# P V gathered in two blocks instead of four, the softmax sums in a place of their own, maxima 18 tiles ahead

## What was changed

The gathers take four key chunks instead of two: chunks 0 to 3 behind unit 22 of their half, chunks 4 to 7 behind unit 3 of the next. The sums of the half before stand behind unit 12 (before unit 13), apart from both gathers. The tiles of maxima run 18 ahead of the half instead of 14. ScalarE still copies the gathered output behind its exp of unit 3.

```diff
         LAG = 5
-        AHEAD = 14
-        BLOCKS = 4
+        AHEAD = 18
+        BLOCKS = 2
         PER = U // BLOCKS
+        GATHER_BEHIND = (22, 3)
         CHUNKS = KC // BLOCKS
-        GATHER_AT = 4
-        BEFORE_SUMS = U - 16 + GATHER_AT
+        BEFORE_SUMS = 13
         ADDED = 6
         A = HG * (ADDED - 1)
-        RAW_AT = GATHER_AT - 1
+        RAW_AT = GATHER_BEHIND[1]
...
                     for e in fills_at(n, u):
                         fill(e)
-                    if u % PER == GATHER_AT - 1:
-                        if u >= PER:
-                            gather(n, u // PER - 1)
-                        elif n > 0:
-                            gather(n - 1, BLOCKS - 1)
+                    if u == GATHER_BEHIND[0]:
+                        gather(n, 0)
+                    if u == GATHER_BEHIND[1] and n > 0:
+                        gather(n - 1, 1)
                     if u == BEFORE_SUMS - 1 and n > 0:
                         make_sums(n - 1)
             gather(NH - 1, BLOCKS - 1)
```

## The program it belongs to

```python
q = split_heads(layernorm(x) @ Wq.T); k = split_heads(ctx @ Wk.T); v = split_heads(ctx @ Wv.T)
scores = einsum('bhqd,bhkd->bhqk', q, k) / sqrt(32)      # masked where mem_mask is False
attn = softmax(scores, axis=-1)
out = einsum('bhqk,bhkd->bhqd', attn, v)                 # merged, then @ Wo.T
x = x + out
x = x + sigmoid(xr @ W_r.T) * (square(relu(xk @ W_k.T)) @ W_v.T)   # xr, xk: mixes of layernorm(x) and its row before
```

## Baseline

| what | value |
|---|---|
| median of 3 runs | 3144.9 us (3144.18 to 3146.53) |
| the profiled execution, its span | 3143.51 us, 3141.7 us |
| busy: TensorE, VectorE, ScalarE, GpSimd | 97%, 69%, 49%, 56% of the span |
| score matmuls (L562) | 2048, 417 ns each |
| maximum matmuls (L601) | 2048, 408 ns each |
| gather matmuls (L574) | 4096 in the records, 494.9 us busy |
| reductions on VectorE (L686) | 2048, 678 ns each, 408.6 us idle before them |
| exp on ScalarE (L672) | 2048, 623 ns each |
| adds on GpSimd (L643) | 1024 of 1301 ns and 256 of 1288 ns |

### One profiled run, no edit

How to read it: one execution, slowest core, us unless ns; L and a number is a source line. 1 busy time by engine, 2 the same in 40 slices (tenths; PEclk the granted TensorE clock), 3 DMA queues, 4 the chain that set the end, 5 groups by cost and what they waited for, 6 DMA issues and landing times. The chain is left out here.

```text
span 3141.7 us, 46798 instructions
## 1 busy us (share of the span) xinstructions
PE 3039.7 (97%) x16048; PEld 2007.1 (64%) x16048; DVE 2167.1 (69%) x3801; ACT 1553.1 (49%) x2894; POOL 1772.7 (56%) x1353
## 2 busy tenths in 40 slices
PE   8999999789999999999999999999986999999998
PEld 6888888545555555555555555555535888888887
DVE  5444455277777777777777777777726777777875
ACT  3222222136666666666666666666653433433442
POOL 0000000049999999999999999999971222222120
PEclk9999999879999999999999999999987999999999
DMA  6655555443232323232323232323203233233221
GB/s 216 214 192 209 190 207 177 153 118 96 69 96 69 96 69 96 69 96 69 96 69 96 69 96 70 96 70 96 59 25 108 67 107 107 64 96 107 91 69 54
DMA packets 209970, 331.20 MB, mean 105 GB/s; under 512 B 40064, under 2 KB 74952, under 8 KB 209800
## 3 DMA queue, kind: packets, MB, share of 16 engines
q1 hardware_dynamic: 209800, 329.06, 34.6%
HBM read 209.20 MB, written 118.10 MB: 104 GB/s over the span
## 5 line engine op out<-in xcount | busy, mean ns | idle before, releaser
L686 DVE TENSOR_REDUCE b_part_max<-b_m 128x1 f32<-128x512 f32 x2048 | 1259.4, 678 | 408.6 <-PE b_m L601 408.6
L643 POOL TENSOR_TENSOR b_acc<-b_acc,b_prob 128x512 f32<-128x512 f32 x1024 | 1276.3, 1301 | 0.0
L672 ACT ACTIVATE b_prob<-b_score 128x512 f32<-128x512 f32 x2048 | 1039.0, 623 | 301.7 <-PE b_score L562 191.3
L562 PE MATMUL b_score<-b_q_stack,b_k_stack 99*128 99x512 f32 x2048 | 843.7, 417 | 14.5 <-DMA b_q_stack<-b_max_half 13.4
L601 PE MATMUL b_m<-b_k_stack,b_q_stack 97*128 97x512 f32 x2048 | 817.0, 408 | 23.5 <-DMA b_k_stack<-mask_rows 23.2
L562 PEld LDWEIGHTS b_score<-b_q_stack,b_k_stack 99*128 99x128 f32 x2048 | 385.9, 189 | 370.4 <-issue 211.2
L574 PE MATMUL b_out<-b_prob,b_v_in 128*32 128x512 f32 x4096 | 494.9, 601 | 1.0 <-ACT b_prob L672 1.0
L601 PEld LDWEIGHTS b_m<-b_k_stack,b_q_stack 97*128 97x128 f32 x2048 | 393.4, 192 | 114.8 <-DVE b_part_max L686 44.4
L643 POOL TENSOR_TENSOR b_acc<-b_prob 128x512 f32<-128x512 f32 x256 | 320.6, 1288 | 133.2 <-ACT b_prob L672 133.2
L252 POOL TENSOR_TENSOR a_rstd<-a_variance,a_power 128x4 f32<-128x4 f32 x16 | 16.2, 1012 | 527.6 <-DVE a_variance L312 527.6
L574 PEld LDWEIGHTS b_out<-b_prob,b_v_in 128*32 128x32 f32 x4096 | 107.1, 109 | 238.8 <-issue 176.5
(11 more groups left out here) (92 smaller groups left out, 2805.2 us busy)
## 6 DMA issues: line engine op xcount, KB each, us to landing
b_q_stack<-q_half SPq DMA_DIRECT2D x192, 256.0 KB, 4.5
b_k_stack<-k_half SPq DMA_DIRECT2D x384, 128.0 KB
q_half<-a_q_out SPq DMA_DIRECT2D x32, 1024.0 KB, 5.4
k_half<-a_k_out SPq DMA_DIRECT2D x32, 1024.0 KB, 5.8
a_x_in<-in_x_dram SPq DMA_DIRECT2D x16, 1024.0 KB, 7.7
a_c_in<-in_ctx_dram SPq DMA_DIRECT2D x16, 1024.0 KB, 5.5
v_rows<-a_v_out SPq DMA_DIRECT2D x64, 256.0 KB, 3.0
b_v_in<-v_rows SPq DMA_DIRECT2D x32, 512.0 KB, 6.8
```

The source lines that it names most:

```text
L562: nc.tensor.matmul(score[place(n, u) % RING][:], k_stack[p][:, h, kc * P:(kc + 1) * P], q_stack[p][:, n % 2, h, :], start=True, stop=True) ...
L643: nc.gpsimd.tensor_tensor(total[:, h, :], prob[0][:, h, :] if kc == 1 else total[:, h, :], prob[kc][:, h, :], ALU.add).then_inc(pool_added, 1)
L672: nc.scalar.activation(prob[kc][:, h, :], score[place(n, u) % RING][:], ACT.Exp).then_inc(read_out, 1)
L686: nc.vector.tensor_reduce(part_max[t % 2][:, col, j:j + 1], bank[:], mybir.AxisListType.X, ALU.max).then_inc(m_free, 1)
```

## Expected

The prediction took TensorE to bound the attention stage. It summed -0.3 (switch), -0.2 (old waits) and +0.8 (new waits) to about +0.25 us a half, 16 us in all: 3159 us, 8 in 10 between 3128 and 3180.

## Timing with the edit

Run time went up by 1.1%.

The changed kernel takes 3178.9 us (median of 4 runs, 3176.9 to 3180.82) against 3145.72 us before: ratio 1.0106, 95% interval 1.0088 to 1.0123, 33 us slower. The profiled execution has a span of 3179.0 us against 3141.7. Nearly all of these 37.3 us lie in the attention stage: from the first to the last copy of a gathered output it takes 1648.9 us before (693.2 to 2342.1) and 1684.0 us after (696.7 to 2380.7), 35.1 us more, or 26.17 and 26.73 us for each of 63 steps.

The account below looks back on a forecast made before the run.

Parts of the forecast that it names:

- TensorE sets the pace: Attention stage: TensorE has no idle time, one half takes 26.10 us and 64 halves 1,670 us.
- a switch costs 0.3 us: TensorE around gathers and sums: three groups a half instead of four save about 0.3 us a half, 19 us in all.
- the mechanism and the side: Longer attention runs outlast four maximum banks, which cover about nine tiles; about +0.25 us a half, slower given 0.57.
- the long run's wait: Unit 23 to unit 3, 13 units and 14 fills: TensorE waits about 0.65 us for VectorE's reductions.
- old waits: Waits of some 0.2 us in each half of the kernel before, claimed to go.
- the run of ten that holds the transpose: Ten-unit run of score and maximum matmuls: waits perhaps 0.1 to 0.2 us on ScalarE and VectorE.
- the third run: Run of nine units between groups: the forecast gave it no wait of its own.
- the earlier maxima change the order only: Attention stage, maxima 18 tiles ahead instead of 14: claimed to change only the order, with no time term.
- The strongest way to the other side: Attention runs: banks hide the longer runs, only the switch counts, about 3,122 us; faster was given 0.23.

## Review

### Why the time rose, and why the forecast had the side but half the size

**The main cause.** Longer uninterrupted runs of score and maximum matmuls on TensorE outlast the four PSUM banks that VectorE empties. (A unit of a run is one score matmul and a tile of maxima; 32 units are a half, and the attention stage has 64 halves.) TensorE makes a tile of maxima every 0.47 us, VectorE reduces one in 0.60 us. In the runs of eight units before the change the banks hide nearly all of the difference; in the run of thirteen units and fourteen tiles after it the last five tiles come at VectorE's pace. With the reduction cut to half of the columns, and every matmul kept, the changed kernel fell from 3178.9 to 3113.1 us and the kernel before from 3144.1 to 3133.4: waiting for VectorE costs 65.8 us after the change and 10.7 before it. The 20.3 us between the two kernels with the halved reduction are the gain of the change: one switch fewer a half, a switch being TensorE's passage from such a run to a gather or the sums and back. 55.1 lost and 20.3 won are the measured 34.8 us (33.2 against the kernel before as it ran beside the changed one).

**Right: TensorE sets the pace, and a switch costs 0.3 us.** The forecast read this price from the records, as the steps around a gather that exceed the usual ones: 19 us for 64 halves. The two kernels with the halved reduction differ by 20.3 us.

**Right: the mechanism and the side.** The forecast took the time of the last tile of the long run from the pace of reductions: 6.5 us after the first tile. It starts 6.57 us after it (1512.79 to 1519.36).

**Mis-sized: the long run's wait.** This is the step that failed. For each half the forecast saved 0.3 us of switch and 0.2 us of old waits, and added 0.65 us of wait in the run of thirteen units and 0.1 to 0.2 in the run of ten that holds the transpose. Read from the kernels with the whole and with the halved reduction, the same four are 0.32, 0.17, 0.84 and 0.16 us; the third run, set at nothing, waits 0.02. So the long run's wait is the term that was off: the run takes 7.34 us, and 6.50 with the halved reduction. Its last tile is 0.73 us late, 6.57 us after the first where it takes 5.84 without waits (1502.33 to 1508.17). On top of this, a tile that has waited is followed by the gather 0.43 us later (1519.36 to 1519.79), a tile on time by 0.32 (1508.17 to 1508.49); this 0.11 us, visible before the change at the one run that already waited (1526.42 to 1526.85), was left out. The missing 0.19 us a half are 12 us. Another 3 us went in the adding up: -0.3 - 0.2 + 0.8 is +0.3 us a half, 19 us and 3164, and not +0.25 and 3159.

**Wrong: "the earlier maxima change the order only".** The move from 14 to 18 tiles is not free. The changed kernel with the maxima 14 tiles ahead, as before, took 3159.9 us, 19 us less. The move takes the transpose, with its 0.52 us of VectorE, from the head of the long run into the run behind the sums, and puts a fourteenth reduction into the long one: the long run went from 7.10 to 7.34 us, the other from 4.93 to 5.03. That the cost comes from VectorE's full banks and not from the move itself was seen by moving it elsewhere: in the kernel before, 18 tiles took 3141.7 us against 3145.4, and in the changed kernel with the halved reduction 14 and 18 tiles took 3112.5 and 3113.1.

The sum, however, had been worked out for 18 tiles: it has fourteen tiles in the long run and the transpose in the run of ten, and its 6.5 us to the last tile fit the 6.57 there, not the 6.33 with 14 tiles ahead (from the transpose at 1500.49 to the last tile at 1506.82). That the kernel with 14 tiles came out at 3159.9 us, next to the predicted 3159, is luck. What the sentence hid is that more than half of the loss could be undone without touching the gathers.

**The strongest way to the other side,** about 3,122 us if the banks hid the longer runs, is near what the changed kernel takes with the halved reduction, 3113.1: the gain is there, and it is the reductions that take it back. By the forecast's own terms, 0.3 and 0.2 us less in each of 64 halves, this way would have been 3113 us.

**What stays open.** With the first gather and the sums moved so that the runs have 10, 11 and 11 units, the changed kernel took 3174.4 us. That is 4.5 us less, where 9 to 19 were expected; the half that was looked at accounts for 0.11 us, 7 us in all, and the difference was not traced.

### What to carry to other kernels

Where two engines share work through a few buffers, a mean utilisation (74% for VectorE in this stage) says nothing about a burst: compare the pace of producer and consumer within the longest uninterrupted run, count how many items the buffers cover (here nine tiles), and treat the breaks between runs as the time in which the slower engine catches up. Before merging such breaks to save their switching cost, ask which engine was using them. And settings that "only change the order" have to be placed in this count too: moving one small item from one burst to another was worth 19 us here.

### What was not expected of the hardware

A matmul that follows a delayed tile starts 0.11 us later behind it than usual: a gather 0.43 us after it instead of 0.32, a score matmul 0.34 (1517.56 to 1517.90) instead of 0.24 (1516.08 to 1516.32). So a wait at the end of a run costs 0.11 us more than the wait itself. The records show one difference that goes with it: the weights of a tile on time are loaded ahead (1515.84 for the tile at 1516.08), those of a delayed tile at its own start (both 1519.36). The score matmul behind a gather looks the same: its weights load at its own start (both 1512.45), and the next matmul follows after 0.34 us instead of 0.23. That the load causes the 0.11 us was not tested.

And the idle time of weight loads behind reductions rose by 84.5 us (44.4 to 128.9) where the run time showed 55.1 us of added waiting: that view names the cause, but overstates its price.
